# Writing the band mask into the score banks with TensorE instead of ScalarE

### Which function is being tuned?

```python
def xattn(x, cond):                      # x: (32, 64, 512)
    q, k, v = Wq x + bq, Wk cond + bk, Wv cond + bv
    k, v = pad(k, 8, 7), pad(v, 8, 7)    # along the positions
    idx = arange(T)[:, None] + arange(16)[None, :]
    dots = einsum('bhdt,bhdtw->bhtw', q, k[idx]) * hd ** -0.5
    out = einsum('bhtw,bhdtw->bhdt', softmax(dots), v[idx])
    return Wo out + bo
x = x + xattn(layernorm(x), ctx)
x = x + (layernorm(x) @ dequantised(W) + bias)
```

### Which lines change?

The mask tile becomes bf16 and holds +1e30 in place of -1e30. Ahead of each bank's scores TensorE multiplies it by the negative identity into the bank, with a start flag, and waits for the exponential of the bank's last use instead of for the fill. ScalarE's fill and its semaphore go; the two products that gave the banks their first mask, with the f32 identity, go too.

```diff
-MASKED = -1e30
+MASKED = 1e30
...
-        window = sb("window", [P, KB])
+        window = sb("window", [P, KB], BF16)
...
-        windowed = sem("windowed")
...
-            def window_bank(at, k):
-
-                act.wait_ge(exped, at.after(8, k))
-                act.activation(ps_s[k % S_BANKS][:, :].rearrange("p (c w) -> p c w", w=KB),
-                               window[:, :].unsqueeze(1).broadcast_to([P, 16, KB]),
-                               ACT.Copy).then_inc(windowed, 1)
-
...
-                    if cur:
-                        window_bank(at, s)
...
             def ending(last, prev):
                 exp_bank(last, 5)
-                window_bank(last, 5)
...
                 if k >= S_BANKS:
-                    pe.wait_ge(windowed, at.after(8, k - S_BANKS))
+                    pe.wait_ge(exped, at.after(8, k - S_BANKS))
                 elif at.k > 0:
-                    pe.wait_ge(windowed, at.shift(-1).after(8, LAST_ON_BANK[k]))
+                    pe.wait_ge(exped, at.shift(-1).after(8, LAST_ON_BANK[k]))
+                pe.matmul(bank[:, :].rearrange("p (c w) -> p c w", w=KB), minus_ident[:, :],
+                          window[:, :].unsqueeze(1).broadcast_to([P, 16, KB]),
+                          start=True, stop=False, skip_group_check=True)
...
             pe.wait_ge(consts_ready, 1)
-            for bank in ps_s:
-                pe.matmul(bank[:, :].rearrange("p (c w) -> p c w", w=KB), ident[:, :],
-                          window[:, :].unsqueeze(1).broadcast_to([P, 16, KB]),
-                          start=True, stop=False, skip_group_check=True)
             pe.wait_ge(wt_copied, 3)
```

### What did one profiled run look like?

How to read it: one execution, slowest core, us unless ns; L and a number is a source line. 1 busy time by engine, 2 the same in 40 slices (tenths; PEclk the granted TensorE clock), 3 DMA queues, 4 the chain that set the end, 5 groups by cost and what they waited for, 6 DMA issues and landing times.

```text
span 327.1 us, 9556 instructions
## 1 busy us (share of the span) xinstructions
PE 269.9 (83%) x3809; PEld 183.3 (56%) x3809; DVE 272.3 (83%) x500; ACT 238.3 (73%) x476; POOL 188.4 (58%) x158
## 2 busy tenths in 40 slices
PE   6936966798979987998789897998799797879874
PEld 2313545674666556664666566655666366666642
DVE  5699598996989699896989698969987679799775
ACT  4622673999497968898697949796788829775942
POOL 8700856558353796369835895379636955436110
PEclk9965697999999999999999999999999989999999
DMA  4796237613662077404861367306740526100203
GB/s 140 170 133 98 73 48 172 66 42 47 124 91 69 21 92 141 138 2 55 181 113 45 45 119 130 98 12 76 160 83 2 58 42 97 68 2 2 98 35 128
DMA packets 148422, 27.12 MB, mean 83 GB/s; under 512 B 135441, under 2 KB 139669, under 8 KB 148377
## 3 DMA queue, kind: packets, MB, share of 16 engines
q1 hardware_dynamic: 147512, 25.98, 41.5%
q10 hardware_dynamic: 864, 0.53, 0.8%
HBM read 13.91 MB, written 4.19 MB: 55 GB/s over the span
## 4 chain that ended last, share of the span: by engine, by line
PE 39%; DVE 26%; ACT 22%; issue 12%; POOL 1%; ACTq 0%; DVEq 0%; POOLq 0%
PE ps_m L1203 7%; PE ps_o L1184 7%; DVE v_diag L839 6%; ACT att L669 5%; PE ps_s L1141 4%; PE ps_m L1216 4%; DVE v_parts L828 3%; ACT xn L548 3%; PE ps_m L1104 3%; PE ps_t L1166 3%; ACT probs L643 2%; ACT ps_s L649 2%; PE ps_m L1112 2%; PE ps_m L1121 2%; PE ps_s L1151 2%
## 5 line engine op out<-in xcount | busy, mean ns | idle before, releaser
L498 POOL TENSOR_TENSOR probs<-probs,inv_sum 128x1024 f32<-128x1024 f32 x32 | 61.2, 1913 | 60.4 <-DVE inv_sum L856 60.4
L1184 PEld LDWEIGHTS ps_o<-pt,v_diag 128*128 128x128 f16 x1488 | 49.9, 99 | 51.2 <-issue 30.8
L1184 PE MATMUL ps_o<-pt,v_diag 128*128 128x64 f16 x1488 | 54.4, 194 | 24.5 <-DVE pt L860 16.4
L643 ACT ACTIVATE probs<-ps_s 128x512 f32<-128x512 f32 x64 | 38.3, 598 | 49.8 <-PE ps_s L1151 49.4
L839 DVE TENSOR_SCALAR v_diag<-v_parts,batch_of_row 128x2048 f16<-128x2048 f16 x64 | 58.7, 958 | 15.7 <-PE ps_o L1184 15.6
L1141 PE MATMUL ps_s<-k_diag,q_diag 128*128 128x64 f16 x1536 | 58.7, 197 | 2.4 <-DMA q_diag<-q_parts 2.4
L1141 PEld LDWEIGHTS ps_s<-k_diag,q_diag 128*128 128x128 f16 x1536 | 56.8, 101 | 5.1 <-issue 4.3
L845 DVE TENSOR_REDUCE row_max<-ps_s 128x16 bf16<-128x512 f32 x64 | 43.3, 677 | 9.7 <-PE ps_s L1141 9.6
L669 ACT ACTIVATE att<-ps_o 32x256 f32<-32x256 f32 x124 | 46.0, 371 | 2.9 <-PE ps_o L1184 1.8
L492 POOL TENSOR_TENSOR half_sum<-probs 128x512 f32<-128x512 f32 x32 | 42.0, 1312 | 10.1 <-ACT probs L643 10.1
L860 DVE TENSOR_TENSOR pt<-ps_t,pt 128x512 f16<-128x512 f32 x62 | 40.2, 649 | 0.2 <-ACT pt L658 0.2
(11 more groups left out here) (135 smaller groups left out, 428.4 us busy)
## 6 DMA issues: line engine op xcount, KB each, us to landing
x_sb<-in_x SPq DMA_DIRECT2D x8, 512.0 KB, 4.1
c_sb<-in_ctx SPq DMA_DIRECT2D x8, 512.0 KB, 3.9
q_diag<-q_parts SPq DMA_DIRECT2D x128, 32.0 KB, 2.5
xr_sb<-in_x SPq DMA_DIRECT2D x8, 512.0 KB, 3.9
k_diag<-k_parts SPq DMA_DIRECT2D x28, 128.0 KB, 2.4
result<-x SPq DMA_DIRECT2D x14, 256.0 KB, 2.6
x<-in_L_ffn_qweight SPq DMA_DIRECT2D x4, 256.0 KB, 4.5
k_diag<-k_parts ACTq DMA_DIRECT2D x4, 128.0 KB, 4.9
```

Of the source, the lines that this page charges most:

```text
L498: pool.tensor_tensor(src, src, inv_sum[:, o % 2, :].unsqueeze(2).broadcast_to([P, CELLS, KB]), ALU.mult).then_inc(normed, 1)
L643: act.activation(bank_of_probs(k), ps_s[k % S_BANKS][:, :], ACT.Exp, scale=float(HD) ** -0.5).then_inc(exped, 1)
L1184: last = pe.matmul(value_banks(at, q // 2)[:, q % 2, cell:cell + 64], v_diag[:, vp, 4 * q + j, half * HH:(half + 1) * HH, :, :] .rearrange ...
```

### How long did it take before?

| | |
|---|---|
| median of 3 runs | 328.02 us (327.09 to 328.35) |
| the profiled execution's own time | 328.88 us |
| its span, first to last instruction | 327.1 us |
| mean granted TensorE clock | 0.956 of full speed |
| TensorE products (PE) | 269.9 us busy, 83% of the span |
| VectorE (DVE) | 272.3 us, 83% |
| ScalarE (ACT) | 238.3 us, 73% |
| GpSimd (POOL) | 188.4 us, 58% |
| share of the chain that ended last | PE 39%, DVE 26%, ACT 22%, issue 12% |

### What was expected?

No engine was taken to bound alone; a chain of waits passes between them. Saving 1.3 us less 0.44 nets 0.87 us a step, 5 to 6 us over six to seven steps, cut to 4: 324.0 us, range 318.5 to 330.5.

### What happened to the run time?

The edit saved 1.2% of the run time.

The changed kernel takes 323.33 us (median of 4 runs, 322.15 to 325.42) against 327.55 us before (4 runs, 327.07 to 328.35): a ratio of 0.9876, 95% interval 0.9843 to 0.9909, so 1.2% faster. Its profiled execution spans 321.5 us at a mean granted clock of 0.961; before it was 327.1 us at 0.956.

What follows compares the result with a forecast made beforehand.

Steps and rivals of the forecast that it cites:

- Only fills on the chain count: ScalarE's mask fills: three in one step's chain of waits, 0.11, 0.60 and 0.60 us, 1.3 us together, would be saved.
- Most fills were slack: Of ScalarE's 62 fills, 37.6 us, most stand in idle time, as ScalarE waits in most slots for the shifted scores.
- TensorE's price: Added mask products on TensorE: 0.22 us each, the chain passing the scores twice a step, so 0.44 us come back.
- The sum: Net gain of 0.87 us a step, over six to seven regular steps of the eight: 5 to 6 us.
- The discount: 5 to 6 us cut to 4, since VectorE is as busy as TensorE and shorter ScalarE stretches soon meet another wait.
- The start: First two f32 fills on TensorE become two bf16 products ahead of the wait for q_diag; counted as nothing.
- The way to the other side: TensorE's order sets the pace nearly everywhere; half or more of 64 products cost 0.22 us each: about 334 us.

### Why was the prediction right?

The main cause of the gain: three of the eight mask fills in a step stood on ScalarE ahead of work that others waited for, and taking them away gives more than the mask products on TensorE cost. With plain copies put back on ScalarE at the fills' places, for nobody to read, the kernel took 330.41 us against 323.33 us; with only those three of a step 330.77 us; with only the other five 324.43 us. The mechanism was forecast rightly; that the sizes came out so near is in part luck. The lengths of steps below are read from the starts of the row maximum on VectorE, eight in a step; a regular step took 35.56 us before and 34.73 after.

- **Only fills on the chain count.** The prediction took from the chain of waits that 0.11, 0.60 and 0.60 us of fill, 1.31 us a step, lay on the path. The runs gave 1.27 us a step (36.00 with all copies back, 34.73 without). The make-up differs. Two fills stood ahead of x2t, the transposed input of the linear layer, for which VectorE waited: without them 1.03 us are won, of which 0.30 are given back two slots on. The third fill, of which the chain counted only 0.11 us, wins 0.52 us, in the slot in which TensorE had waited for ScalarE's k_parts ahead of a projection. So the chain named the right three fills, but not what each was worth, and that the two sums agree owes something to luck.
- **Most fills were slack.** ScalarE was busy for 238.3 us of 327.1 before and for 209.0 of 321.5 after, so most of the freed time turned into waiting. The five copies outside the three changed a regular step by 0.01 us. But ScalarE waited for the shifted scores in 27 of the 64 slots by the profile before, and not in most of them, as the prediction had it.
- **TensorE's price.** Two products of 0.22 us a step were forecast, by the product with the row maximum. With both the copies and the products the step took 36.00 us, against 35.56 us with the fills alone: 0.44 us. The sum is right and its parts are not: the time grew by 0.43 and 0.22 us in two slots, as much as three products, and fell by 0.21 us in a third, where a pair of v_diag operations on VectorE started later beside a GpSimd operation and ran 0.21 us shorter (last section). In the kernel with each mask product made twice, two of them in a row took 0.43 us. The Trainium skill, page "TensorE: Matmul & The Clock Gate", section "Back-to-back issue gap", gives two figures for 512 columns: about 216 ns for a product by itself and about 131 ns sustained; the 0.43 us of the trace agree with the first and not with the second.
- **The sum.** Net 0.87 us a step was forecast and 0.83 measured. Taken over six to seven steps that was to be 5 to 6 us. It was won in five: 0.82 us in each of four steps, and 0.93 in the last but one with the clock's part set aside. The second step won 0.10 us, as the gain ahead of x2t is not yet there (slots 1 to 2 took 2.41 us before and 2.62 after), and the last one lost 0.50. The first step won 1.66 us and the last but one a further 1.58, but in stretches in which TensorE's granted clock was at half in the kernel before and not in the changed one.
- **The discount.** The prediction took 5 to 6 us down to 4 because a shorter ScalarE stretch would meet VectorE. The medians differ by 4.2 us, and the steps give about 3.7 us without the clock's parts. What took the sum down there is the number of steps that have the gain and the loss in the last one; that VectorE's load did it isn't shown. The amount was right, and its reason is not what was seen in these executions.
- **The start.** Nothing was counted for the two f32 products that went; the first row maximum stood at 24.13 us before and 24.14 us after.
- **The way to the other side.** TensorE setting the pace nearly everywhere, with some 334 us, did not come about. (By its own terms, half of 64 products at 0.22 us each, it would be 7.0 us more, some 335 us.) But it is nearer than before: with each mask product made twice the kernel took 327.26 us, and the whole gain was spent.

What stays open is why the clock fell at these places, whether the change bears on it, how often it does so in the runs that were not profiled, and what the earlier release of the bank is worth by itself, for no run had the mask products without it.

### What carries over to other kernels?

Price a removed operation by where it stands in its engine's order: walk the chain for one step, count only the instances that have a waiting consumer behind them, and subtract the new operation's time for each pass of the chain through its new engine. This names the instances that matter; it does not give the exact worth of each, as the fill that had 0.11 us of the chain and was worth 0.52 shows. Copies into a tile that nobody reads, put back at chosen places, test this at little cost: they give an engine its load back without giving back a wait. The new chain bounds what the next such trade costs: here it has five passes through TensorE's mask products in a step, 1.1 us at 0.22 us each, and a second product in every slot cost 0.68 us. Before a gain is put down to the edges of a kernel, look at the granted clock there: here a fall of the clock in either execution was worth more than the change in any one step.

### What did the runs show of the hardware?

VectorE's v_diag (128x2048 f16) takes 0.73 to 1.77 us in the changed kernel. In the traces a pair of them took 2.33 us when it started 0.05 us behind the start of a GpSimd operation of 1.16 us, and 1.92 us when it started 0.46 us behind it. Another pair in each step, beside a GpSimd operation of 1.28 us, took 2.29 us in the kernel before and 2.08 us in the changed one:

```profile
178.33 2.29 DVE L839 TENSOR_SCALAR v_diag<-v_parts,batch_of_row 128x2048 f16<-128x2048 f16 x2
178.13 1.28 POOL L492 TENSOR_TENSOR half_sum<-probs 128x512 f32<-128x512 f32 x1
...
174.63 2.08 DVE L828 TENSOR_SCALAR v_diag<-v_parts,batch_of_row 128x2048 f16<-128x2048 f16 x2
174.21 1.28 POOL L491 TENSOR_TENSOR half_sum<-probs 128x512 f32<-128x512 f32 x1
```

All four pairs ended 1.21 to 1.22 us behind the end of the GpSimd operation, however late they had started, while a pair with no GpSimd operation beside it took 1.40 us (at 163.12 us before). So a delay of TensorE was partly made good by the overlap that it took away. The Trainium skill, "GPSIMD Engine Reference", section "Specifications", says that GpSimd's SBUF interfaces are shared with VectorE and contend with VectorE instructions in a 2-port perf mode or with two SBUF inputs; the trace agrees, as far as VectorE's times beside GpSimd go, but whether v_diag is of one of these kinds no run here shows.

TensorE's granted clock fell for a stretch near the end in some of the executions. In the kernel before, the second of two groups of eight f16 products of the linear layer ran at full clock (start us, us); the last wait in front of it was 2.0 us for ScalarE:

```profile
312.58 1.89 PE L1216 MATMUL ps_m<-w_ffn,x2t 128*128 128x512 f16 x8
...
316.98 1.89 PE L1216 MATMUL ps_m<-w_ffn,x2t 128*128 128x512 f16 x8
```

After, behind the same wait of 2.0 us:

```profile
305.33 1.89 PE L1208 MATMUL ps_m<-w_ffn,x2t 128*128 128x512 f16 x8
...
309.72 3.42 PE L1208 MATMUL ps_m<-w_ffn,x2t 128*128 128x512 f16 x8
```

The same products took 1.5 us longer, and the mean granted clock from 309.5 to 313.5 us was 0.57, so most of that stretch ran at 1.2 and not at 2.4 GHz. Of the six kernels profiled here three had it (the changed one, and those with all and with five copies) and three had not. The kernel before had a late fall of its own instead, from about 260.7 us on, behind a wait of TensorE of 1.96 us for v_pairs; the changed kernel waited 1.73 us there and kept its full clock. Each kernel was profiled once, so nothing here shows whether the place of a fall belongs to the kernel or to the execution.
